# First batch's row work, x1 transposes and first FFN tile's weights spread over sixteen of the last attention steps; FFN weights laid out tile by tile; last rows by ScalarE and VectorE

**Trace summary.** How to read it: one execution, slowest core, us unless ns; L and a number is a source line. 1 busy time by engine, 2 the same in 40 slices (tenths; PEclk the granted TensorE clock), 3 DMA queues, 4 the chain that set the end, 5 groups by cost and what they waited for, 6 DMA issues and landing times.

```text
span 1531.3 us, 29373 instructions
## 1 busy us (share of the span) xinstructions
PE 1495.2 (98%) x7572; PEld 1089.7 (71%) x7572; DVE 1186.9 (78%) x3014; ACT 859.0 (56%) x1951; POOL 450.1 (29%) x580
## 2 busy tenths in 40 slices
PE   7989999999999999999999999999889999999997
PEld 6866676766767667676676776767558888878886
DVE  7778999989989899899998999989867643444413
ACT  4566676776767767667676676766632432222211
POOL 0033443444434444344443444434300000000000
PEclk9999999999999999999999999999989999999999
DMA  8733223232232322323323222232332210010000
GB/s 295 259 93 97 67 71 92 65 92 71 71 93 65 86 78 70 94 65 78 86 66 97 66 79 84 65 93 71 97 102 77 77 56 1 0 55 0 28 1 27
DMA packets 109937, 119.78 MB, mean 78 GB/s; under 512 B 36944, under 2 KB 79824, under 8 KB 109904
## 3 DMA queue, kind: packets, MB, share of 16 engines
q1 hardware_dynamic: 109616, 118.58, 27.5%
q10 hardware_dynamic: 288, 0.79, 0.2%
HBM read 97.30 MB, written 21.95 MB: 78 GB/s over the span
## 4 chain that ended last, share of the span: by engine, by line
PE 93%; DVE 3%; DMA 1%; SPq 1%; ACT 1%; issue 0%; DVEq 0%
PE banks L408 17%; PE banks L410 16%; PE banks L409 16%; PE banks L511 14%; PE banks L497 14%; PE banks L520 3%; PE banks L489 2%; PE banks L486 2%; PE banks L488 2%; PE banks L490 2%; PE banks L487 2%; PE banks L542 1%; PE banks L532 1%; DMA x_all<-x_dram 1%; PE banks L429 1%; DMA wr_in<-wq_ropeT_dram 0%
## 5 line engine op out<-in xcount | busy, mean ns | idle before, releaser
L794 ACT ACTIVATE prob_t<-banks 128x512 f32<-128x512 f32 x512 | 305.7, 598 | 243.4 <-PE banks L497 243.3
L1227 DVE TENSOR_REDUCE negmax<-banks 128x1 f32<-128x512 f32 x512 | 348.9, 687 | 71.1 <-PE banks L410 65.6
L813 ACT ACTIVATE prob<-banks,negmax 128x512 f32<-128x512 f32 x512 | 352.8, 689 | 81.9 <-DVE negmax L1227 36.6
L912 POOL TENSOR_TENSOR w_neg<-below,w_neg 128x256 f32<-128x256 f32 x384 | 316.1, 823 | 129.2 <-DVE w_pos L1018 97.0
L497 PE MATMUL banks<-ident,prob 128*128 128x128 f32 x2048 | 306.2, 272 | 2.7 <-ACT prob_t L794 2.7
L497 PEld LDWEIGHTS banks<-ident,prob 128*128 128x128 f32 x2048 | 254.8, 140 | 70.1 <-ACT prob L813 3.0
L408 PE MATMUL banks<-kv_lo,qe_hi 128*128 (+1 forms) x512 | 256.2, 500 | 1.1 <-DVE qe_lo L967 1.1
L511 PE MATMUL banks<-prob_t,c_now 128*64 128x512 f32 x1024 | 233.8, 599 | 0.0
L410 PE MATMUL banks<-kv_hi,qe_hi 128*128 (+1 forms) x512 | 201.0, 393 | 0.0
L409 PE MATMUL banks<-kv_hi,qe_lo 128*128 (+1 forms) x512 | 200.7, 392 | 0.0
L912 POOL TENSOR_TENSOR w_neg<-below,minus 128x256 f32<-128x256 f32 x64 | 47.4, 741 | 506.3 <-DVE above L1008 506.3
(11 more groups left out here) (134 smaller groups left out, 2189.5 us busy)
## 6 DMA issues: line engine op xcount, KB each, us to landing
m_now<-m_rows SPq DMA_DIRECT2D x64, 512.0 KB, 3.4
inv_sum<-inv_row SPq DMA_DIRECT2D x128, 128.0 KB, 3.1
m_rows<-m_st SPq DMA_DIRECT2D x16, 512.0 KB, 4.0
w_in<-w_ffn_dram SPq DMA_DIRECT2D x64, 128.0 KB, 2.9
c_now<-c_rows SPq DMA_DIRECT2D x64, 128.0 KB, 4.0
dq<-w_out SPq DMA_DIRECT2D x64, 128.0 KB, 2.6
dq_in<-dq SPq DMA_DIRECT2D x22, 256.0 KB, 2.8
wn_in<-wq_nope_dram SPq DMA_DIRECT2D x16, 256.0 KB, 4.2
```

The source lines that it names most:

```text
L794: act.activation(m["prob_t"][:, u, s, :, t * P:(t + 1) * P], bank(4 + tau % 2).rearrange("p (j q) -> p j q", j=TB), ACT.Copy).then_inc(pro ...
L813: act.activation(m["prob"][:, tau, :], bank(tau % 4), ACT.Exp, bias=m["negmax"][:, tau:tau + 1], accum_out=m["rowsum"][:, u, tau:tau + 1]) ...
L912: pool.tensor_tensor(m["w_neg"][:, :], m["below"][:, i, :], m["minus1"][:, :] if i == 0 else m["w_neg"][:, :], ALU.add).then_inc(pool_step, 1)
L1227: dve.tensor_reduce(m["negmax"][:, tau:tau + 1], bank(tau % 4), AX_X, ALU.max, negate=True).then_inc(max_done, 1)
```

**Old kernel.**

| | before |
|---|---|
| median of 3 runs | 1533.1 us (1531.46 to 1533.36) |
| profiled execution | 1533.12 us, span 1531.3 us |
| TensorE (PE) busy | 1495.2 us, 98% |
| VectorE (DVE) busy | 1186.9 us, 78% |
| ScalarE (ACT) busy | 859.0 us, 56% |
| GpSimd (POOL) busy | 450.1 us, 29% |
| mean granted TensorE clock | 0.992 |
| share of TensorE in the chain that ended last | 93% |

**Reference program.**

```python
def attention(h):                       # 32 heads, 128 nope + 64 rope dims
    q = ((h @ Wq_c.T + bq_c) @ Wq_up.T + bq_up)           # through 192
    kv = h @ Wkv_c.T + bkv_c                              # 64 + 64
    kvu = kv[..., :64] @ Wkv_up.T + bkv_up                # k_nope, v
    k = concat(k_nope, kv[..., 64:])
    attn = softmax(q @ k.T / sqrt(192))
    return (attn @ v)  @ Wo.T  summed over heads  + bo    # Wo: 512 x 128, shared

def ffn(h):                             # hidden 1376
    dq = nf4_quant_dequant              # per block of 64: scale by absmax, nearest of 16 levels
    return (silu(h @ dq(w1).T) * (h @ dq(w2).T)) @ dq(w3).T

x = x + ln(attention(ln(x)))
x = x + ln(ffn(ln(x)))                  # ln: (x - mean) / sqrt(var + 1e-5)
```

**Modification.** Steps 46 to 63 are no longer in a loop. From step 46 on (SIDE_AT), eleven steps have a side product on TensorE in turn 2, through bank 6: four rows of batch 0's output projection (steps 46 to 49), the three weight transposes of tile 0 (50 to 52), and the four transposes of x1 (58 to 61). The queries of the next step, which need the same bank, are issued there in turn 5 in place of turn 3, and finished by ScalarE and VectorE in turn 6 in place of turn 4. The layer norms of batch 0's rows are made by VectorE in turn 2 of steps 46 to 58, with the inverse deviation by GpSimd (power -0.5) and the shift of the rows by ScalarE. The rest of the last step's attention is put between the products of the first FFN tile. FFN weights lie in one tensor, tile by tile. At the end of the kernel three of the last four rows are shifted by ScalarE and finished by one VectorE operation each, in place of two.

```diff
--- before.py
+++ after.py
@@ -68,10 +68,20 @@
...
+SIDE_AT = NP - 18
+SIDE = {SIDE_AT + t: ("row", t) for t in range(TB)}
+SIDE.update({SIDE_AT + 4 + w: ("weights", w) for w in range(3)})
+SIDE.update({SIDE_AT + 12 + t: ("turn", t) for t in range(TB)})
+
...
+
+def side_of(n):
+
+    return SIDE.get(n) if isinstance(n, int) else None
...
-        ("w1_hi", [P, HT, FP], F32R), ("w1_lo", [P, HT, FP], F32R),
-        ("w2_hi", [P, HT, FP], F32R), ("w2_lo", [P, HT, FP], F32R),
-        ("w3_hi", [P, FT, H], F32R), ("w3_lo", [P, FT, H], F32R),
-        ("x1t_hi", [P, HT, S], F32R), ("x1t_lo", [P, HT, S], F32R),
...
+        ("w_all", [P, FT, 6, H], F32R), ("hid", [P, S], F32),
...
+    for k, name in enumerate(("w1_hi", "w1_lo", "w2_hi", "w2_lo", "w3_hi", "w3_lo")):
+        m[name] = m["w_all"][:, :, k, :]
...
@@ -173,12 +187,16 @@
 
         def weights_bank(i, w):
 
-            return bank((0, 1, 4)[w] if i == 0 else 2 + w % 2)
+            return bank(6 if i == 0 else 2 + w % 2)
+
+        def turn_bank(b, t):
+
+            return bank(6 if isinstance(b, int) and b == 0 else 2 + t % 2)
...
@@ -327,12 +347,7 @@
 
             def step(n, u, first=False, last=False):
                 begun = not (first and u == 0)
-                if last:
-                    sp.wait_ge(m_loaded[1], 16 * (NP - 2) + 32)
-                    sp.dma_start(m["wo"][:, :], woT).then_inc(ffn_consts, 16)
-                    sp.dma_start(m["bo"][:, :], bo.partition_broadcast(P)).then_inc(ffn_consts, 16)
-                    load_x1(0)
-                else:
+                if not last:
                     load_m(n + 1, 1 - u, not begun)
...
             for n in range(2):
                 step(n, n, first=True)
-            with sp.Fori(1, NP // 2 - 1) as i:
+            with sp.Fori(1, SIDE_AT // 2) as i:
                 for u in range(2):
                     step(2 * i + u, u)
-            step(NP - 2, 0)
-            step(NP - 1, 1, last=True)
-            assert W12_AT + 2 * H <= (NCH - 3) * CH
-            sp.wait_ge(chunk_out[0], 8 * (NCH - 2))
-            sp.wait_ge(chunk_out[1], 8 * (NCH - 2))
+            sp.dma_start(m["wo"][:, :], woT).then_inc(ffn_consts, 16)
+            sp.dma_start(m["bo"][:, :], bo.partition_broadcast(P)).then_inc(ffn_consts, 16)
+            load_x1(0)
+            for u in range(2):
+                sp.wait_ge(chunk_out[u], 8 * DQ_CHUNKS)
             load_dq(0)
+            for n in range(SIDE_AT, NP):
+                if n == SIDE_AT + 8:
+                    load_dq(1)
+                step(n, n % 2, last=(n == NP - 1))
...
+            def turn(b, t):
+
+                pe.wait_ge(xn_done, TB * b + t + 1)
+                if not (isinstance(b, int) and b == 0) and t >= 2:
+                    pe.wait_ge(x1t_split, TB * b + t - 1)
+                for k in range(HT):
+                    last = pe.transpose(turn_bank(b, t)[:, k * P:(k + 1) * P], m["xn"][:, t, k * P:(k + 1) * P],
+                                        m["ident"][:, :])
+                last.then_inc(x1t_psum, 1)
+
+            def side_product(n):
+
+                what, i = SIDE[n]
+                pe.wait_ge(q_split, 2 * n + 2)
+                if what == "row":
+                    if i == 0:
+                        pe.wait_ge(ffn_consts, 32)
+                    project(0, i, bank(6))
+                elif what == "weights":
+                    turn_weights(0, i)
+                else:
+                    turn(0, i)
+
+            def side_read(n):
+
+                what, i = SIDE[n]
+                if what == "row":
+                    pe.wait_ge(y_done, i + 1)
+                elif what == "weights":
+                    pe.wait_ge(wt_split, i + 1)
+                else:
+                    pe.wait_ge(x1t_split, i + 1)
 
...
@@ -565,13 +621,12 @@
                         queries(n, 1, u)
                     if tau == 2 and not (isinstance(n, int) and n < 2):
                         values(n - 2, u, bank(7))
-                    if tau == 3 and not last:
+                    if tau == 2 and side_of(n):
+                        side_product(n)
+                    if tau == 5 and side_of(n):
+                        side_read(n)
+                    if tau == (5 if side_of(n) else 3) and not last:
                         queries(n + 1, 0, 1 - u)
-                    if last and 3 <= tau < 3 + TB:
-                        if tau == 3:
-                            pe.wait_ge(q_split, 2 * NP)
-                            pe.wait_ge(ffn_consts, 32)
-                        project(0, tau - 3, bank(6))
 
...
@@ -584,35 +639,13 @@
                 prelude(b)
             step(0, 0, first=True)
             step(1, 1)
-            with pe.Fori(1, NP // 2 - 1) as i:
+            with pe.Fori(1, SIDE_AT // 2) as i:
                 for u in range(2):
                     step(2 * i + u, u)
-            step(NP - 2, 0)
-            step(NP - 1, 1, last=True)
-            for tau in range(4, 8):
-                transposes(8 * (NP - 1) + tau, tau)
-            turn_weights(0, 0)
-            turn_weights(0, 1)
-            pe.wait_ge(probt_done, 8 * NP - 1)
-            turn_weights(0, 2)
-            pe.wait_ge(y_done, TB)
-            values(NP - 2, 0, bank(6))
-            for j in range(TB):
-                attend(NP - 1, 1, j)
-            values(NP - 1, 1, bank(7))
-
-            def turn(b, t):
-
-                pe.wait_ge(xn_done, TB * b + t + 1)
-                if t >= 2:
-                    pe.wait_ge(x1t_split, TB * b + t - 1)
-                for k in range(HT):
-                    last = pe.transpose(bank(2 + t % 2)[:, k * P:(k + 1) * P], m["xn"][:, t, k * P:(k + 1) * P],
-                                        m["ident"][:, :])
-                last.then_inc(x1t_psum, 1)
-
-            for t in range(TB):
-                turn(0, t)
+            for n in range(SIDE_AT, NP):
+                step(n, n % 2, last=(n == NP - 1))
+            transposes(8 * (NP - 1) + 4, 4)
+            transposes(8 * (NP - 1) + 5, 5)
 
...
@@ -648,14 +681,23 @@
                     if first:
                         pe.wait_ge(wt_split, 3 * i + 2 if i > 0 else 3)
                     up_or_gate(b, i, 0)
+                    if first and i == 0:
+                        transposes(8 * (NP - 1) + 6, 6)
+                        transposes(8 * (NP - 1) + 7, 7)
+                        values(NP - 2, 0, bank(6))
                     if first and i + 1 < FT:
                         turn_weights(i + 1, 0)
+                        if i == 0:
+                            for j in range(TB):
+                                attend(NP - 1, 1, j)
                         if 0 <= i - 1 - PROJECT_AT < TB:
                             pe.wait_ge(y_done, TB + i - PROJECT_AT)
                         turn_weights(i + 1, 1)
                     up_or_gate(b, i, 1)
                     if first and i + 1 < FT:
                         turn_weights(i + 1, 2)
+                    if first and i == 0:
+                        values(NP - 1, 1, bank(7))
                     if PROJECT_AT <= i < PROJECT_AT + TB and not last:
                         if first:
...
@@ -799,8 +841,33 @@
...
+            def side_hi(n):
+                what, i = SIDE[n]
+                if what == "weights":
+                    weights_hi(0, i)
+                elif what == "turn":
+                    turned_hi(0, i)
+
+            def shift_rows(b, some):
+                act.wait_ge(x1_in, 16)
+                act.wait_ge(off_a_done, 1)
+                for t in some:
+                    x1 = m["x1"][:, b % 2, t, :]
+                    act.activation(x1, x1, ACT.Identity, bias=m["off2"][:, t:t + 1]).then_inc(x1_moved, 1)
+
...
@@ -814,24 +881,25 @@
...
-                    if tau == 2 and last:
+                    if tau == 0 and isinstance(n, int) and n == SIDE_AT:
                         act.wait_ge(bvs_done, 1)
                         sum_of_heads(0)
-                    if tau == 4 and not last:
+                    if tau == 3 and side_of(n):
+                        side_hi(n)
+                    if tau == 4 and isinstance(n, int) and n in (SIDE_AT + 5, SIDE_AT + 6):
+                        shift_rows(0, range(2 * (n - SIDE_AT - 5), 2 * (n - SIDE_AT - 4)))
+                    if tau == (6 if side_of(n) else 4) and not last:
                         queries_hi(2 * n + 2, 0, 1 - u)
...
-            step(NP - 2, 0)
-            step(NP - 1, 1, last=True)
-            evacuate(NP - 1, 4, 1)
-            evacuate(NP - 1, 5, 1)
-            load_root_table(m["root2"][:, 0:1], m["eps2"])
-            evacuate(NP - 1, 6, 1)
-            evacuate(NP - 1, 7, 1)
...
@@ -893,6 +941,10 @@
             batch(B - 1, last=True)
             load_root_table(m["root2"][:, 1:2], m["eps2"])
             deviation("b", B - 1, 0)
+            act.wait_ge(off_done, 1)
+            for t in range(1, TB):
+                x1 = m["x1"][:, (B - 1) % 2, t, :]
```

(195 more changed lines are left out.)

45 lines of the change are left out of this document (14 added, 31 removed).

**Forecast.** The prediction took TensorE to bound the attention steps, a plain step lasting 16.00 us. Its terms, -15.5 (passage) + 18 (late queries) + 3 (row work) - 1.4 (tail), gave +4 us: 1537 us, range 1526 to 1545.

**Outcome.** Change in run time: +1.2%.

The changed kernel takes 1550.28 us (median of 4 runs, 1548.31 to 1551.71) against 1532.33 us; the ratio is 1.0116, with a 95% interval of 1.0098 to 1.0134: about 18 us slower. The span of the profiled execution went from 1531.3 to 1549.6 us.

The account below looks back on a forecast made before the run.

Parts of the forecast that it names:

- The passage from the last attention step to the first FFN products: From 1085.63 to 1135 us: 11.3 us of TensorE idle and about 4.5 extra at half clock; about 15.5 us should go.
- the moved TensorE work: In each of eleven attention steps: about 0.9 us of TensorE work, neutral because it was paid before too.
- The tail: At the kernel's very end: VectorE's eight row operations become five, ScalarE doing the shifts; about 1.4 us gained.
- The row work: In the attention steps: put on VectorE, which has 1.34 us free in a step; perhaps 3 us more over all.
- The late queries: At the end of each of eleven steps: TensorE stalls 1.4 to 1.8 us for the next queries; 15 to 20 us.
- the clock at full speed in the steps: In the eleven steps with new stalls: the sum held no term for a lower granted TensorE clock.
- The strongest way named for a faster end: In the eleven steps: VectorE and ScalarE run turn 6 ahead, stall only 0.3 us a step; about 1521 to 1525 us.

**Why the prediction was wrong.**

The main cause of the 18 us: the side products (the rows of the output projection, the weight transposes and the x1 transposes that eleven attention steps now make on TensorE) need the PSUM bank of the next step's queries, so those queries were moved from turn 3 of the step's eight turns to turn 5 and finished in turn 6, where too little work of TensorE is left to cover them. With the queries put back to turn 4, behind the product with the compressed keys, and all else kept, the kernel took 1525.39 us (0.9941 of before); with the queries late and nothing else added to the kernel before, it took 1553.32 us (1.0123 of before). In the changed kernel, 1550.28 us, the clock of TensorE fell behind seven of the eleven waits, and that added 11 us to the waits themselves; the passage to the FFN had become shorter meanwhile, so that 18 us are left in all.

The prediction was 1537 us, with a range of 1526 to 1545. Point by point, each of its steps with the measured size:

- The passage from the last attention step to the first FFN products would give back 15.5 us of TensorE idle and low clock, and the moved TensorE work would be neutral, since it was paid before too. Right. From the head of the last step to the end the kernel needs 24.6 us less. Of that 1.7 is the tail and about 6.5 is work that now stands in the steps (0.86 us for each of four projections and 0.44 for each of seven sets of four transposes, by the starts of the matmuls around them; the prediction had about 0.9 for each). About 16.4 us of waste are gone. The half clock in the passage had lasted 13.7 us with 9.89 us of work, where the prediction read 8.90 us of work at it.
- The tail would give 1.4 us. It gives 1.7.
- The row work would cost VectorE 3 us more. About 0.5 us is left of the 42.8 us by which the steps grew, when 6.5 of moved work, 24.8 of stalls and 11.0 of clock are taken off. It is a remainder, not measured by itself.
- The late queries would stall each of eleven steps by 1.4 to 1.8 us, put into the sum as 18. The mechanism was right and the size low: it is 24.8 us. The recorded waits are 21.6 us: 1.74 us in the four projection steps, inside the range, and about 2.1 us in the seven others. On top come 0.29 us a step, 3.2 over all, since the overlap of TensorE's records is lost at a wait; the same 0.29 us stands in the kernel with the late queries alone, whose steps grew by 1.88 us with waits of 1.59. In the seven steps VectorE starts the maximum of turn 6 later: in a transpose step at 1087.64, about 0.75 us after TensorE ended that turn's scores, since it still had two additions to make (0.88 us), and in a projection step 0.4 us after. The prediction let it start at once, as it does with the queries late alone, where the wait is 1.6 us. That the split of the side product on VectorE, 0.69 us in turn 4, is what pushes it from there is argued from the order of its instructions, not tested by itself.
- The sum had the clock at full speed in the steps. This step failed, and it is the largest miss: seven waits of about 2.1 us were each followed by about 3.4 us at a granted clock of 0.50, 1.2 GHz in place of 2.4 (0.52 from 1090.5 to 1094.0), in which the score matmuls started 0.43 us apart in place of 0.23. Behind the four waits of 1.74 us it stayed at 1.00. With four matmuls that compute nothing needed put into each of the eleven gaps, the longest wait fell to 1.2 us, the clock held, the steps that had taken 20.4 us took 18.85, and the 17 steps from 46 to 62 took 303.4 in place of 314.4 us: 11 us of clock.

In sum, measured: -16.4 - 1.7 + 24.8 + 11.0 + 0.5 = 18.2 us, where the prediction had -15.5 - 1.4 + 18 + 3 = 4. Of the 14 us between them the clock is 11 and the stalls are 7, and the row work, the passage and the tail give back 4. The prediction priced this very thing for the old passage, 4.5 us of half clock behind its idle time, and did not carry it over to the idle time that it forecast. Without the 11 us of clock the sum would lie inside the range.

The Trainium skill's page "TensorE: Matmul & The Clock Gate", in its Part 1 on the clock gate, says that the array's clock is gated by how busy the engine has been and knows only a half and a full rate, 1.2 and 2.4 GHz. The trace agrees: stretches here read 0.50 or 1.00, and means between them come from rows that hold both.

The strongest way named for a faster end was that ScalarE and VectorE would run ahead in turn 6 and hide the late queries, for 1521 to 1525 us. They don't: VectorE reaches that maximum late, not early, and then idles 1.42 us for the query's high part. The gain it would have brought was real: with the queries in turn 4, behind 3.65 us of TensorE work on the compressed keys, where their finishing is covered, the kernel took 1525.39 us.

**What to carry to other kernels.**

When work is put into a full pipeline, what it displaces can cost more than the work: list which instructions move because a bank or buffer is now taken, and follow each chain from its new place to the next point where TensorE needs it, counting how much TensorE work lies in between. Where a forecast has new idle time on TensorE, look at the granted clock behind idle times of that length in the trace at hand, and add its price to the sum. Here the kernel that kept its new order got the clock back with matmuls that compute nothing needed, but removing the wait was worth more: 8 against 25 us.

**What the runs showed of the hardware that was not expected.**

- TensorE's granted clock went to 0.50 behind every one of seven waits of 2.03 to 2.12 us and behind none of the waits of 1.73 to 1.75, 1.6 or 1.2 us, all within otherwise full steps. Each fall cost about 1.55 us, three quarters of the wait itself. In the three weight steps TensorE had been running again at 1.00 for about 1.3 us when the clock fell (the wait of step 50 ended at 908.44, the clock fell at about 909.7); in the four transpose steps it fell within 0.1 us of the wait's end. That shorter gaps keep the clock is shown by the kernel with the filled gaps; that the length of a wait alone decides is not shown.
- A set of four 128x128 transposes put between a values' product and the next scores cost TensorE 0.44 us, less than its own record of 0.60.
- Forty-four superfluous matmuls in idle time made the kernel some 8 us faster by the medians, and 10.7 us by the profiled spans.
- TensorE's busy time hides this: it was 1495.2 us before and 1503.8 after, and the slower matmuls count as busy. The mean clock of the span, 0.992 before and 0.990 after, does not show it either, since the passage's low clock went (13.7 us at 0.50) and that of the steps came (seven times 3.4 us); windows behind the waits do.
